# Clipping two weight matrices, part of the last additions and a new instruction order across four engines of a gated block

### What is the reference?

```python
x = x + tanh(g_xattn[0]) * xattn(layernorm(x), ctx)   # fp8 blocks of 128, 256x256 context per batch
x = x + tanh(g_ffn[0]) * ffn(layernorm(x), w_gate, w_up, w_down, ln_weight)

def weight_quant(w):                       # to -1, 0, 1 times the mean magnitude
    s = 1.0 / clip(mean(abs(w)), EPS)
    return clip(round(w * s), -1.0, 1.0) / s
def activation_quant(x):                   # rows to 8 bits, by the row's largest magnitude
    s = 127 / clip(max(abs(x), axis=-1), EPS)
    return clip(round(x * s), -128, 127) / s
def ffn(x, w_gate, w_up, w_down, ln_weight):
    h = silu(bit_linear(x, w_gate)) * bit_linear(x, w_up)     # 256 -> 1024
    return bit_linear(rms_norm(h, ln_weight), w_down)         # 1024 -> 256
```

### What does the change do?

The clip of the up and the down weights goes from VectorE to GpSimd; the gate weights stay on VectorE. GpSimd's centring is written as x times -1 plus the mean, in place of (x minus the mean) times -1. The last addition of tiles 2, 3 and 4, one VectorE instruction each before, is a scaling by ScalarE (PSUM to SBUF) and an addition by GpSimd; the down product's bank is free after the scaling. The rounding of the up weights goes from VectorE to GpSimd and that of the down weights from GpSimd to ScalarE; `weigh_h(3)` goes from GpSimd to VectorE; the evictions of `q3T` (tiles 2, 5, 7) go to ScalarE, the quantising of tiles 3 and 5 to VectorE. GpSimd centres tiles 5 and 7 of `x` and tiles 1, 2 and 7 of `x1`; the others are ScalarE's or VectorE's. All five engine lists but the DMA queue's are put in a new order. `SPLIT` is empty. The diff, with the unused helpers that it removes, most of VectorE's and all of TensorE's order left out:

```diff
+        Y_SHARED = (2, 3, 4)
...
+        def wait_y(eng, t):
+            shared = t in Y_SHARED
+            eng.wait_ge(s_yp if shared else s_y, sum((m in Y_SHARED) == shared for m in range(t + 1)))
...
-                pool.tensor_scalar(xc[:, t, :], x_sb[:, t, :], mv[:, t, 0:1], -1.0, ALU.subtract,
-                                   ALU.mult).then_inc(s_xc[t], 1)
+                pool.tensor_scalar(xc[:, t, :], x_sb[:, t, :], -1.0, mv[:, t, 0:1], ALU.mult,
+                                   ALU.add).then_inc(s_xc[t], 1)
...
-                pool.tensor_scalar(x1c[:, t, :], x1[:, t, :], mv2[:, t, 0:1], -1.0, ALU.subtract,
-                                   ALU.mult).then_inc(s_x1c[t], 1)
+                pool.tensor_scalar(x1c[:, t, :], x1[:, t, :], -1.0, mv2[:, t, 0:1], ALU.mult,
+                                   ALU.add).then_inc(s_x1c[t], 1)
...
+            def add_x1(t):
+                pool.wait_ge(s_ya, Y_SHARED.index(t) + 1)
+                pool.tensor_tensor(y[:, t, :], y[:, t, :], x1[:, t, :], ALU.add).then_inc(s_yp, 1)
+
+            def ternary(w):
+                pool.wait_ge(s_wround[w], 1)
+                if w >= 2:
+                    pool.wait_ge(s_wT, 2 * (w - 1))
+                pool.tensor_scalar(w_tern[:, w % 2, :], w_int[:, w % 2, :], 1.0, -1.0, ALU.min,
+                                   ALU.max).then_inc(s_wtern[w], 1)
+
             root_1(0)
             scale_x(0)
+            scale_ctx(0)
+            ctx_gain(0)
             x_gains(0)
-            centre_x(6)
-            scale_ctx(0)
+            centre_x(5)
+            attn_gain(0)
             centre_x(7)
+            root_1(1)
             weight_unit(GATE)
-            ctx_gain(0)
-            root_1(1)
-            attn_gain(0)
-            scale_ctx(1)
+            round_weights(UP)
+            ternary(UP)
             attn_gain(1)
+            scale_x(1)
+            centre_x1(1)
+            weight_unit(UP)
             ctx_gain(1)
             x_gains(1)
-            scale_x(1)
             root_2(0)
-            weight_unit(UP)
+            centre_x1(2)
+            root_2(1)
+            row_scales(0)
             attn_gain(2)
-            round_weights(DOWN)
             attn_gain(3)
-            centre_x1(2)
-            centre_x1(3)
+            row_scales(1)
+            quant_2(1)
+            ternary(DOWN)
             weight_unit(DOWN)
-            row_scales(0)
-            root_2(1)
-            row_scales(1)
-            centre_x1(4)
+            weigh_h(0)
             root_2(2)
-            weigh_h(0)
             root_3(0)
             weigh_h(1)
+            quant_2(2)
             root_3(1)
+            down_gains(0)
             row_scales(2)
+            centre_x1(7)
+            root_2(3)
             weigh_h(2)
-            centre_x1(6)
             root_3(2)
-            root_2(3)
-            weigh_h(3)
-            down_gains(0)
-            quant_2(3)
+            row_scales(3)
+            quant_3(1)
             root_3(3)
+            weigh_h(4)
+            root_3(4)
             down_gains(1)
-            row_scales(3)
-            weigh_h(4)
             weigh_h(5)
-            root_3(4)
-            quant_3(3)
-            down_gains(2)
-            down_gains(3)
             root_3(5)
             weigh_h(6)
+            down_gains(2)
             root_3(6)
+            down_gains(3)
             weigh_h(7)
+            add_x1(2)
             root_3(7)
             down_gains(4)
             down_gains(5)
             down_gains(6)
+            add_x1(3)
             down_gains(7)
+            add_x1(4)
...
+            def scale_down(t):
+                act.wait_ge(s_dmm, t + 1)
+                act.wait_ge(s_dgain, t + 1)
+                act.activation(y[:, t, :], ps_down[t], ACT.Copy, scale=down_gain[:, t:t + 1]).then_inc(s_ya, 1)
+
             centre_x(0)
+            centre_x(1)
             centre_x(2)
+            halve_x(0)
             centre_x(4)
-            centre_x(5)
-            ctx_diagonal(0)
-            halve_x(0)
             gates_tanh()
             abs_sum(GATE)
-            halve_ctx(0)
+            move_x(0)
+            ctx_diagonal(1)
             abs_sum(UP)
             round_weights(GATE)
+            move_ctx(0)
             abs_sum(DOWN)
-            move_ctx(0)
             move_weights(0)
+            halve_ctx(1)
             move_weights(1)
-            halve_ctx(1)
-            halve_x(1)
             centre_x1(0)
             move_weights(2)
+            halve_x(1)
             move_weights(3)
-            centre_x1(1)
             move_ctx(1)
             quant_2(0)
             move_x(1)
-            move_q2(0)
+            round_weights(DOWN)
             gate(0)
-            quant_2(1)
+            centre_x1(4)
+            square_sum(0)
+            gate(1)
             centre_x1(5)
-            gate(1)
             move_q2(1)
-            square_sum(0)
+            move_weights(4)
+            square_sum(1)
             gate(2)
-            square_sum(1)
-            quant_2(2)
+            centre_x1(6)
+            quant_3(0)
             gate(3)
+            move_q2(2)
             square_sum(2)
-            move_q2(2)
-            centre_x1(7)
-            move_weights(5)
             gate(4)
-            quant_3(0)
+            quant_2(3)
             square_sum(3)
+            move_q3(0)
+            move_q2(3)
             gate(5)
-            move_q3(0)
             move_down_sums()
-            quant_3(1)
-            move_q2(3)
             square_sum(4)
+            gate(6)
+            quant_3(2)
+            square_sum(5)
             move_q3(1)
-            gate(6)
-            square_sum(5)
-            quant_3(2)
             gate(7)
+            move_q3(2)
             square_sum(6)
             quant_3(4)
             move_q3(3)
-            quant_3(5)
+            scale_down(2)
+            square_sum(7)
             move_q3(4)
-            square_sum(7)
+            scale_down(3)
             quant_3(6)
+            move_q3(5)
             move_q3(6)
+            scale_down(4)
+            move_q3(7)
 
...
             x1_aggr(7)
-            row_invert3(0)
             h_amax(1)
+            row_amax2(3)
             gated(3)
+            row_max2(3)
             row_max3(1)
-            row_amax2(3)
-            move_weights(4)
-            row_max2(3)
+            row_invert2(3)
             row_invert3(1)
-            row_invert2(3)
+            move_weights(5)
             gated(4)
             h_amax(2)
+            weigh_h(3)
+            row_max3(2)
             h_amax(3)
+            row_invert3(2)
             gated(5)
-            row_max3(2)
-            residual(0)
-            row_invert3(2)
             row_max3(3)
             h_amax(4)
             row_invert3(3)
+            residual(0)
             gated(6)
             row_max3(4)
-            residual(1)
+            quant_3(3)
             h_amax(5)
             row_invert3(4)
-            move_q3(2)
             row_max3(5)
+            residual(1)
+            row_invert3(5)
             gated(7)
-            row_invert3(5)
-            residual(2)
+            quant_3(5)
             h_amax(6)
             row_max3(6)
-            residual(3)
             row_invert3(6)
-            move_q3(5)
             h_amax(7)
             row_max3(7)
             row_invert3(7)
             quant_3(7)
-            residual(4)
             residual(5)
-            move_q3(7)
             residual(6)
             residual(7)
...
-                pe.wait_ge(s_q3T[t], 1)
+            def down_wait(t):
                 same = [n for n in range(t) if (n in DOWN_X) == (t in DOWN_X)]
-                if same:
-                    pe.wait_ge(s_y, same[-1] + 1)
+                if same and same[-1] in Y_SHARED:
+                    pe.wait_ge(s_ya, Y_SHARED.index(same[-1]) + 1)
+                elif same:
+                    wait_y(pe, same[-1])
                 elif t in DOWN_X:
                     pe.wait_ge(s_q2T[B - 1], 1)
                 if t == 0:
                     pe.wait_ge(s_dsums, 1)
-                for c in range(FC):
+
+            def down(t):
+                if t in SPLIT:
+                    pe.wait_ge(s_q3Th[1], 1)
+                else:
+                    pe.wait_ge(s_q3T[t], 1)
+                    down_wait(t)
+                for c in range(FC // 2 if t in SPLIT else 0, FC):
                     pe.matmul(ps_down[t], q3T[:, t % 2, c, :], wdT[:, c, :], start=(c == 0), stop=False)
                 pe.matmul(ps_down[t], unbias[:, :], wd_sum[:, :], start=False, stop=True).then_inc(s_dmm, 1)
 
...
```

More of the change, by code:

```diff
@@ L147, in flamingo_gated_block @@
         amax3 = sb("amax3", [P, T])
+        amax3_more = sb("amax3_more", [P, 1])[:, :]
         m3 = sb("m3", [P, T, 2])
@@ L221, in flamingo_gated_block @@
         s_wround = [sem("gate_rounded"), sem("up_rounded"), sem("down_rounded")]
-        s_wtern = sem("weight_ternary")
```

(213 more changed lines are left out.)

### What does the profiler show before the change?

How to read it: one execution, slowest core, us unless ns; L and a number is a source line. 1 busy time by engine, 2 the same in 40 slices (tenths; PEclk the granted TensorE clock), 3 DMA queues, 4 the chain that set the end, 5 groups by cost and what they waited for, 6 DMA issues and landing times.

```text
span 78.0 us, 1372 instructions
## 1 busy us (share of the span) xinstructions
PE 48.7 (62%) x400; PEld 33.3 (43%) x400; DVE 64.4 (82%) x160; ACT 55.2 (71%) x76; POOL 60.7 (78%) x88
## 2 busy tenths in 40 slices
PE   0000336596586388784199779578599887869660
PEld 0000023596475086540054336136185465757640
DVE  0288978959999998992999999988993999789940
ACT  6050286999999599740589899999869999892200
POOL 6857499499999238749579999999999999997300
PEclk9999999999999975899957999999999999999999
DMA  1899999995000000000000000000000003003042
GB/s 28 273 276 331 301 380 351 368 416 233 0 0 0 4 8 4 0 0 0 0 0 0 0 0 4 0 0 8 0 0 0 0 22 117 0 19 124 0 182 87
DMA packets 4859, 6.90 MB, mean 88 GB/s; under 512 B 244, under 2 KB 3572, under 8 KB 4852
## 3 DMA queue, kind: packets, MB, share of 16 engines
q1 hardware_dynamic: 4852, 6.82, 25.4%
HBM read 5.77 MB, written 1.05 MB: 87 GB/s over the span
## 4 chain that ended last, share of the span: by engine, by line
POOL 37%; DVE 27%; issue 21%; PE 5%; ACT 4%; DMA 3%; DVEq 0%; POOLq 0%
POOL hw L480 13%; DVE h L969 5%; POOL x1c L453 4%; POOL m L484 3%; DMA x_sb<-in_x_dram 3%; DVE amax L981 3%; POOL xc L349 3%; POOL m L449 3%; POOL x_v L356 2%; POOL c_v L365 2%; ACT wuT L614 2%; DVE x L905 2%; DVE x L911 2%; DVE w_int L864 2%; DVE xqT L869 1%
## 5 line engine op out<-in xcount | busy, mean ns | idle before, releaser
L480 POOL TENSOR_TENSOR hw<-h,lnw 128x1024 f32<-128x1024 f32 x8 | 18.1, 2274 | 0.0
L654 ACT ACTIVATE silu<-ps_g,row_scale 128x1024 f32<-128x1024 f32 x8 | 8.9, 1113 | 4.0 <-POOL row_scale L472 3.4
L981 DVE TENSOR_REDUCE amax<-hw 128x1 f32<-128x1024 f32 x8 | 9.6, 1214 | 1.9 <-POOL hw L480 1.9
L1255 PE MATMUL ps_g<-wgT,q2T 128*128 128x512 f16 x32 | 9.1, 410 | 3.1 <-ACT silu L654 2.7
L969 DVE SCALAR_TENSOR_TENSOR h<-ps_u,row_scale,silu 128x1024 f32<-128x1024 f32 x8 | 10.2, 1279 | 0.0
L1255 PE MATMUL ps_u<-wuT,q2T 128*128 128x512 f16 x32 | 8.7, 395 | 2.2 <-DVE h L969 2.2
L662 ACT ACTIVATE h_sq<-h 128x1025 f16<-128x1025 f32 x8 | 8.5, 1057 | 0.0
L670 ACT ACTIVATE q<-hw,inv 128x1024 f32<-128x1024 f32 x6 | 6.9, 1154 | 0.5 <-DVE inv L992 0.4
L1298 PE MATMUL ps_d<-wdT,q3T 128*128 128x256 f16 x48 | 6.2, 272 | 1.6 <-DVE y L1012 1.0
L1162 PE MATMUL ps_x<-ident_f,c_pmax 128*32 128x128 f32 x4 | 1.2, 414 | 9.3 <-DVE c_pmax L833 9.3
L570 ACT ACTIVATE xc<-x_sb,mv 128x256 f32<-128x256 f32 x4 | 2.0, 509 | 6.3 <-DVE mv L752 6.3
(11 more groups left out here) (121 smaller groups left out, 151.9 us busy)
## 6 DMA issues: line engine op xcount, KB each, us to landing
x_sb<-in_x_dram SPq DMA_DIRECT2D x4, 256.0 KB, 3.7
ctx_sb<-in_ctx_dram SPq DMA_DIRECT2D x2, 512.0 KB, 5.4
wg_sb<-in_L_ffn_w_gate_dram SPq DMA_DIRECT2D x1, 1024.0 KB, 8.6
wu_sb<-in_L_ffn_w_up_dram SPq DMA_DIRECT2D x1, 1024.0 KB, 11.0
wd_sb<-in_L_ffn_w_down_dram SPq DMA_DIRECT2D x1, 1024.0 KB, 12.1
out_dram<-y SPq DMA_DIRECT2D x3, 256.0 KB, 2.0
lnw<-in_L_ffn_ln_weight_dram SPq DMA_DIRECT2D x1, 512.0 KB, 9.9
out_dram<-y SPq DMA_DIRECT2D x2, 128.0 KB, 1.7
```

The costliest lines, as they stand in the source:

```text
L480: pool.tensor_tensor(hw[:, t % HW_BUFS, :], h[:, t % 3, 0:F], lnw[:, :], ALU.mult).then_inc(s_hw[t], 1)
L654: act.activation(silu[:, t % 2, :], ps_g[:, :], ACT.Silu, scale=row_scale[:, t, GATE:GATE + 1]).then_inc(s_silu, 1)
L981: dve.tensor_reduce(amax3[:, t:t + 1], hw[:, t % HW_BUFS, :], AX.X, ALU.max, apply_absolute_value=True).then_inc(s_amax3, 1)
L1255: last = pe.matmul(ps[:, c * BANK:(c + 1) * BANK], q2T[:, (t // J) % 2, t % J, k, :], wT[:, k, c * BANK:(c + 1) * BANK], start=(k == 0), s ...
```

### How fast was the old version?

| | |
|---|---|
| median of 3 runs | 79.77 us (79.75 to 79.91) |
| profiled execution, its own time | 79.86 us |
| its span in the profile | 78.0 us |
| DVE busy | 64.4 us (82%), 160 instructions |
| POOL busy | 60.7 us (78%), 88 instructions |
| ACT busy | 55.2 us (71%), 76 instructions |
| PE busy | 48.7 us (62%), 400 instructions |
| chain that ended last, by engine | POOL 37%, DVE 27%, issue 21%, PE 5%, ACT 4%, DMA 3% |
| most of it, by line | POOL `hw` L480 13%, DVE `h` L969 5%, POOL `x1c` L453 4% |

### Faster or slower?

Run time went down by 5.2%.

The changed kernel takes 75.67 us in the median of 4 executions (75.62 to 77.39), against 79.83 us before (79.75 to 79.91, 4 executions): a ratio of 0.9477 with a 95% interval of 0.9458 to 0.9496, so 4.2 us faster. The forecast was 77.6 us (75.7 to 80.0). A time behind a ratio is the ratio times the median before (79.69 to 79.83 us).

What follows compares the result with a forecast made beforehand. The prediction took GpSimd and VectorE together as the bound. GpSimd's terms (-6.3, -2.3, +4.0, +1.7) net about -2.9 us, of which 2.2 us reach the end: 79.8 - 2.2 = 77.6 us, range 75.7 to 80.0 us.

Steps and rivals of the forecast that it cites:

- A centring falls to 0.48 us: GpSimd's centrings: seven (8.7 us) become five at 0.48 us each, 2.4 us, which saves 6.3 us.
- What of that lies on the path: Around 34 us, before the row scales and first SiLU: one centring's worth and more, up to 1.8 of 2.28 us.
- The sum of GpSimd's busy time: GpSimd over the kernel: -6.3 centrings, -2.3 weighting, +4.0 clips, +1.7 additions, net about -2.9 us; 2.2 us expected at the end.
- ScalarE got 0.9 us heavier: ScalarE's load: forecast 2 to 3 us heavier, part of it fitting in its 3.42 us of idle time.
- VectorE got 2.0 us lighter: VectorE's load: loses clips, a rounding, evictions, last additions, gains a weighting, centrings, two quantisings; forecast to end slightly lighter.
- The weighting of tile 3 moved to VectorE: Full late stage: one weighting of h leaves GpSimd and saves 2.3 us there.
- The clips on GpSimd at 1.98 us each: Two clips come to GpSimd, each priced as the rounding of equal length, together +4.0 us.
- The rival: GpSimd's clips at the slow centring's pace, up to 9.2 us each; kernel near 83 us; chance of slower 0.16.
- The additions: Three last additions come to GpSimd at about 0.6 us each, +1.7 us.

### Why was the prediction right in its direction and wrong in its size?

The main cause of the measured 4.2 us is the form of GpSimd's centring. With that form alone changed in the kernel before, it took 75.9 us (ratio 0.9523, 0.9496 to 0.9550), 3.8 us less than before. With everything changed except that form, it took 78.0 us (ratio 0.9788, 0.9763 to 0.9813). So the form is worth 3.8 us alone and 2.3 us on top of all the rest, and the rest 1.7 us without it and 0.2 us with it. The measured 75.67 us lie 1.9 us below the forecast and just outside its range.

- **A centring falls to 0.48 us, priced from the quantising of the same shape: right.** It measured 480 ns in the changed kernel.
- **What of that lies on the path: the step that failed.** The forecast put on the path the two centrings before the row scales at 34 us, "up to 1.8 us", and treated the others as load on a busy engine. In the kernel with the form alone changed, GpSimd runs ahead of the kernel before by 0.75 us after the first two of its seven centrings, then by 1.12, 2.45, 3.15 and 3.84 us, and it keeps the 3.84 us to the end. The two centrings at 34 us give 1.33 us of it. The other two of `x1` give another 1.4 us, and the three of `x`, far ahead of the row scales, 1.12 us of the 2.0 us that they got shorter. Behind a centring of `x1` come, in GpSimd's list, roots, row scales and the next weighting of h, which other engines wait for.
- **The sum of GpSimd's busy time, about -2.9 us, as the source of the gain: wrong.** Of this sum 2.2 us were expected at the end. GpSimd's busy time fell by 0.5 us (60.7 to 60.2) and the kernel got 4.2 us faster. With the form alone changed, GpSimd was busy for 56.1 us and the kernel took 75.9 us; in the changed kernel it was busy for 4 us more and took 75.7 us. Work that GpSimd does where nobody waits costs nothing, and a sum over the span cannot see which work that is. The forecast's sum was also incomplete: it left out that one scaling of the context (1.9 us) leaves GpSimd and that one more batch of x1 (0.95 us) is quantised there. ScalarE got 0.9 us heavier (55.2 to 56.1), where 2 to 3 us were expected; VectorE got 2.0 us lighter.
- **The weighting of tile 3 moved to VectorE, 2.3 us: mis-sized.** Moving it back cost 0.8 us. Beside VectorE's weighting GpSimd's own next one took 3.32 us in place of 2.37. Two more were stretched to 2.87 and 2.73 us: each began 0.1 to 0.2 us after a quantising by VectorE that the change had moved there. So GpSimd's seven weightings together took 17.6 us, against 18.1 us for eight before.
- **The clips on GpSimd at 1.98 us each: right** (1.89 us). The rival, minimum and maximum at the pace of the old centring and up to 9.2 us a clip, did not come. The additions took 0.72 us each, 0.6 forecast. Together these moves are near neutral: with clips and additions back on VectorE, and the clip of the down weights placed where GpSimd is idle, the kernel took 76.1 us (ratio 0.9534, 0.9489 to 0.9580, which overlaps that of the changed kernel).
- **The new orders.** With the old centring form they, with the moves, were worth 1.7 us (79.7 to 78.0 us); on top of the cheap form 0.2 us. They and the form thus overlap; that both take away the same waits is likely, but no run separates it. Two kernels with half of the lists new and half old, both with the cheap form, took 76.1 and 76.2 us. So neither half alone gives anything beyond the form; whether the last 0.2 us are more than noise, and which swap brings them, is left open.

### What carries over to other kernels?

Where an engine's instruction recurs in a chain of short steps, compare its duration with that of a like shape on the same engine: another pair of operations for the same value can be more than twice as fast (0.48 in place of 1.15 us here). Where others wait behind it, the whole difference can reach the end, as 2.7 of 2.7 us did for the four centrings of `x1`. Before moving work to an engine with spare time, find what stands behind each of its instructions, not its busy sum; and when GpSimd and VectorE share a stretch, look for instructions that stretch when they meet, since a bad place can cost more than the move brings (2.1 us for one clip here).

### What did the runs show of the hardware?

**Two forms of one centring.** On GpSimd (x - m) * -1 over 128 x 256 f32 took 1145 to 1151 ns in five of the seven centrings of the kernel before (1478 and 1488 ns in the other two); x * -1 + m took 474 to 483 ns in the changed kernel. The quantising on GpSimd, a multiplication by a row's value and an addition of a constant, took 473 to 484 ns over 256 columns and 1113 to 1127 ns over 1024. From 480 and 1117 ns in the changed kernel an estimate is 0.83 ns per column and a fixed 0.27 us. Minimum and maximum over 128 x 2048 took 1894 ns, 0.92 ns per column with the fixed part in it. In section 3.1, "Elementwise — side-by-side cycle accounting", the Trainium skill's page "GPSIMD Engine Reference" says that a body of at most two operations per element is bound by the ports at 1.03 cycles. At its 1.2 GHz that is an estimate of 0.86 ns per column, for either form of the centring. The 0.83 and 0.92 ns agree. The old form took 4.5 ns per column (1150 ns over 256) with two operations as well, and there the measurement decides. As the quantising, too, has the row's value in its first operation, that place alone does not make an instruction slow; whether the subtraction does, no run shows.

**VectorE and GpSimd hold each other up.** A clip by VectorE took 2.80 us in place of 0.69 when it began 0.1 us after a GpSimd weighting of 2.35 us (37.91 against 37.81 us), and it ended 0.5 us after that one (40.71 against 40.16 us). The other way round, GpSimd's weighting took 3.32 us in place of 2.37 when VectorE's weighting of 1.22 us had begun 0.12 us before it (52.29 against 52.41 us). The Trainium skill's page "SBUF — State Buffer" says in "SBUF: two separate sides" that the port pair that the two share "is an **exclusive lock**, not a bandwidth split": between a GpSimd instruction and a VectorE one that has two SBUF inputs or runs in a 2-port mode, who starts first keeps it for the whole instruction. By that rule the clip waits for the end of the weighting and then runs its 0.69 us, 40.16 + 0.69 = 40.85 us; the trace agrees to within 0.14 us (40.71). GpSimd's weighting would wait for 52.29 + 1.22 = 53.51 us and end 2.37 us later, at 55.88 us; it ended at 55.73 us.
